# The row maxima of a softmax, two query tiles by one instruction

## The chip, the cores and the metric

The kernel runs on one core of a Trainium2 chip. The metric is the device time of one launch in microseconds (us), the median of three runs. The core has five engines that work side by side and meet through semaphores: TensorE (PE: matrix products), VectorE (DVE), ScalarE (ACT), GpSimd (POOL) and SyncE (SP, which issues the DMAs here). Matrix products land in PSUM, a memory of eight banks of 128 partitions by 512 float32 values.

## The reference, cut to what matters

Input is x with 16 batches of 512 tokens and 256 channels. Two layers follow each other, each with an attention and a feed-forward part added to the residual. The attention of the second layer, around which the change lies, has 16 heads of 16 channels:

```python
xn = _layernorm(x, axis=-1)
q, k, v = heads(xn @ Wq.T), heads(xn @ Wk.T), heads(xn @ Wv.T)      # (B, 16, 512, 16)
q = q * cos + _rotate_half_interleaved(q) * sin                      # k alike
attn = jnp.einsum('bhnd,bhmd->bhnm', q, k) * scale
attn = jax.nn.softmax(attn, axis=-1)
out = jnp.einsum('bhnm,bhmd->bhnd', attn, v)
x = x + out + _L1_ffn_ref(xn, ...)     # a soft decision tree: products of 8 levels of gates over 256 leaves
```

The first layer has an attention with one head of 256 channels and a gated feed-forward part whose activations and weights are rounded to FP4 in blocks of 16.

## The kernel before

**Batches and positions.** The program is a software pipeline over the 16 batches. A period has 64 positions; at each position every engine does, in a fixed order, what the tables give it. In one period the dense steps of batch p+1 (table DENSE, with the delays in LATER for the other engines) run beside the second layer's attention of batches p and p-1. The whole order is written out ahead, the middle periods are a loop over two periods, and the engines wait for each other by counting semaphores alone. The last period with maxima has no dense steps.

**Units.** A unit is one head and one tile of 128 queries (or keys), 64 of them to a batch. Unit u of the maxima stands at offset OFF_MAX + u = 16 + u from the batch's start, unit u of the exponentials at 42 + u; offsets from 64 on fall into the next period. So each position has one max unit and one exp unit, and each even position the product with V for two exp units (pv).

**The max unit** (max_unit, L692 on TensorE and L1144 on VectorE): one matmul of queries by all 512 keys fills one of two PSUM banks, MX[u % 2] (L697), and VectorE reduces it to the negated maximum of each row in negm (L1150). TensorE may fill unit u when unit u-2 has been read (max_read, L696).

**What becomes of the maxima.** When a group of four heads is done, GpSimd splits the 16 columns of negm into three bf16 parts (split_max, L1285), TensorE transposes them (turn_max, L720, at OFF_NM) into one of the two max banks, ScalarE copies them out (copy_max, L887), and a DMA puts them as three more rows under the queries QS (stack_max, L433). The exp matmul (L705) then gives scores with the maximum already taken off; its first unit of a group waits for that DMA (nm_stacked). ScalarE takes the exponentials (L880), and pv (L716) multiplies by V and by a column of ones. At the end of a group ScalarE copies PV to oT (L885), TensorE transposes it into a max bank (turn_out, L729, at OFF_FIN), and VectorE divides by the sums (normalise, L1153). Before, both transposes took the bank that was not filled at this position (turn_bank, L132).

**Order inside a position** on TensorE (period, L736): the max unit first, then the exp unit, then pv at even positions. At positions in MAX_LAST (L102), and right after an OFF_NM or OFF_FIN, the max unit comes behind pv instead: such a position is called late. Then the transposes, then the dense steps. At 40 and 41 TensorE has no dense step; at 38 it has D_half and D (L650, L655, twelve matmuls). On VectorE (L1162) the max read comes first at each position, then normalise, then the dense steps. At position 54 these are all levels of the leaf products (step leaf, L1073), at 56 and 57 the two halves of rope_k (L369 to L381), and at 58 the statistics of the next batch.

## Time and profile before

| What | us |
|---|---|
| median of three runs | 2455.1 |
| lowest and highest run | 2451.92, 2456.77 |
| span of the profiled execution, first to last instruction | 2448.5 |
| TensorE busy | 2216.3 |
| VectorE busy | 1742.8 |
| ScalarE busy | 1086.5 |
| GpSimd busy | 1044.4 |

The profile is of one execution; its own time is known only by its span, which leaves out what lies around the first and the last instruction. Busy time is the union of an engine's instructions. The matmuls overlap one another in the records: one of 512 columns is shown as about 0.38 us long, but in a row they start 0.22 us apart. The pv block of two units is four records that start within 0.5 us and hold TensorE for 0.97 us.

### The profile page before, as it was taken

The page shows a single profiled execution, that of the slowest core. Times are in us where ns is not written, and L with a number is a line of the kernel's source. Part 1 is how long each engine was busy: PE and PEld are TensorE (multiplying, and loading weights), DVE is VectorE, ACT ScalarE, POOL GpSimd, SP SyncE. Part 2 cuts the span into 40 slices and gives each one's busy share as a digit, 9 for nine tenths or more (in the row PEclk, how much of TensorE's full clock was granted, in tenths as well). Part 3 has the DMA queues.
Part 4 walks back from the last instruction along what each step waited for, and adds up shares of the span by engine and source line. Part 5 has one row for each costly group of instructions (what it writes and reads, how often), then busy time and mean ns, then how long its engine had stood idle before and what let it go on. Part 6 is the DMA issues. An engine that isn't in the chain of part 4 may idle for free.

```text
span 2448.5 us, 39294 instructions
## 1 busy us (share of the span) xinstructions
PE 2216.3 (91%) x11286; PEld 1280.7 (52%) x11286; DVE 1742.8 (71%) x3191; ACT 1086.5 (44%) x2108; POOL 1044.4 (43%) x1057
## 2 busy tenths in 40 slices
PE   4768999998989999998999989898998989999787
PEld 3656464554546455464645546464554646455311
DVE  8567767767776776877777677777768777776552
ACT  2222444444444444544445444544544444454444
POOL 3555534354443434444344454434345443434300
PEclk7979999999999999999999999999999999999899
DMA  3001000010010001001010100101001000100010
GB/s 98 1 19 37 27 29 31 27 45 23 21 38 30 33 28 36 29 22 38 29 36 27 36 26 25 35 30 38 28 25 35 26 33 29 40 27 25 27 46 10
DMA packets 84618, 76.04 MB, mean 31 GB/s; under 512 B 13489, under 2 KB 83888, under 8 KB 84400
## 3 DMA queue, kind: packets, MB, share of 16 engines
q1 hardware_dynamic: 84400, 73.39, 9.1%
q8 instruction: 106, 1.74, 0.3%
q14 instruction: 112, 0.92, 0.1%
HBM read 13.83 MB, written 8.39 MB: 9 GB/s over the span
## 4 chain that ended last, share of the span: by engine, by line
PE 67%; DVE 15%; issue 9%; ACT 4%; SPq 2%; POOL 2%; DMA 1%; DVEq 0%; ACTq 0%; POOLq 0%
PE pv L716 16%; PE dense L298 9%; PE dense L300 8%; PE dense L299 8%; PE max L697 8%; PE exp L705 6%; PE dense L650 3%; PE dense L655 3%; DVE negm L1150 3%; ACT pe_buf L880 2%; SPq L430 2%; DVE th L1073 2%; DVE xn L960 2%; PE dense L643 2%; PE dense L581 1%
## 5 line engine op out<-in xcount | busy, mean ns | idle before, releaser
L880 ACT ACTIVATE pe_buf<-exp 128x512 f32<-128x512 f32 x1024 | 601.8, 597 | 692.4 <-PE exp L705 690.5
L1150 DVE TENSOR_REDUCE negm<-max 128x1 f32<-128x512 f32 x1024 | 686.8, 684 | 306.8 <-PE max L697 295.6
L716 PE MATMUL pv<-pe_buf,V 128*17 128x512 f32 x2048 | 546.4, 613 | 26.7 <-ACT pe_buf L880 22.4
L697 PE MATMUL max<-KS,QS 96*128 96x512 bf16 x1024 | 380.6, 391 | 89.4 <-DVE negm L1150 85.3
L705 PE MATMUL exp<-QS,KS 99*128 99x512 bf16 x1024 | 398.5, 392 | 12.5 <-DMA QS<-nmT 12.5
L697 PEld LDWEIGHTS max<-KS,QS 96*128 96x128 bf16 x1024 | 94.1, 98 | 392.6 <-DVE negm L1150 176.1
L1203 POOL TENSOR_TENSOR hv<-hv,hc 128x704 f32<-128x704 f32 (+1 forms) x80 | 145.8, 1823 | 203.0 <-DVE hc L935 203.0
L298 PE MATMUL dense<-Wgu,qT 128*128 128x352 f32 x512 | 198.7, 388 | 1.8 <-DVE hv L1026 1.8
L1199 POOL TENSOR_TENSOR hv<-hv,rcp 128x704 f32<-128x704 f32 x64 | 88.9, 1389 | 238.5 <-DVE rcp L929 238.5
L716 PEld LDWEIGHTS pv<-pe_buf,V 128*17 128x17 f32 x2048 | 61.4, 96 | 227.0 <-ACT pe_buf L880 127.1
L705 PEld LDWEIGHTS exp<-QS,KS 99*128 99x128 bf16 x1024 | 100.7, 99 | 145.2 <-ACT pe_buf L880 65.6
L299 PE MATMUL dense<-Wgu,qT 128*128 128x352 f32 x512 | 165.2, 323 | 0.0
L300 PE MATMUL dense<-Wgu,qT 128*128 128x352 f32 x512 | 164.9, 322 | 0.0
L1205 POOL TENSOR_TENSOR hv<-hv,hc 128x704 f32<-128x704 f32 (+1 forms) x80 | 146.5, 1831 | 6.3
L1303 POOL TENSOR_TENSOR y<-y,fo 128x256 f32<-128x256 f32 x64 | 46.6, 729 | 230.7 <-DVE fo L1159 230.7
L1207 POOL TENSOR_TENSOR hv<-hv,scl 128x704 f32<-128x704 f32 (+1 forms) x80 | 119.8, 1498 | 6.3
L298 PEld LDWEIGHTS dense<-Wgu,qT 128*128 128x128 f32 x512 | 97.1, 190 | 35.3 <-issue 23.8
L835 ACT ACTIVATE th<-dense 128x352 f32<-128x352 f32 x128 | 59.4, 464 | 122.1 <-PE dense L300 122.1
L960 DVE TENSOR_SCALAR xn<-x,mv,rstd 128x256 f32<-128x256 f32 x128 | 102.7, 832 | 8.4 <-POOL rstd L1217 8.3
L650 PE MATMUL dense<-Wd,hT 128*128 128x256 f32 x384 | 99.1, 396 | 0.9 <-ACT hT L804 0.9
L1250 POOL TENSOR_TENSOR y<-x,bias 128x1024 f32<-128x1024 f32 x16 | 37.9, 2369 | 143.1 <-DMA out<-y 142.8
L299 PEld LDWEIGHTS dense<-Wgu,qT 128*128 128x128 f32 x512 | 96.9, 189 | 3.7
(219 smaller groups left out, 4490.4 us busy)
## 6 DMA issues: line engine op xcount, KB each, us to landing
QS<-parts SPq DMA_DIRECT2D x768, 32.0 KB
KS<-parts SPq DMA_DIRECT2D x768, 32.0 KB
x<-in_L_attn_x SPq DMA_DIRECT2D x16, 512.0 KB, 4.2
out<-y SPq DMA_DIRECT2D x16, 512.0 KB, 3.0
QS<-nmT SPq DMA_DIRECT2D x64, 12.0 KB
y<-in_L_attn_W_qkv SPq DMA_DIRECT2D x1, 768.0 KB, 7.9
pq<-in_L_ffn_w_down SPq DMA_DIRECT2D x1, 704.0 KB, 8.9
parts<-in_L_ffn_w_gate SPq DMA_DIRECT2D x1, 640.0 KB, 5.4
```

The source lines that it names most:

```text
L298: nc.tensor.matmul(out_, lhs[1], rhs[0], start=first, stop=False)
L299: nc.tensor.matmul(out_, lhs[0], rhs[1], start=False, stop=False)
L300: return nc.tensor.matmul(out_, lhs[0], rhs[0], start=False, stop=last)
L650: nc.tensor.matmul(o[:, 0:C], hT[:, j, :], Wd[:, j, :], start=(j == 0), stop=False)
L697: nc.tensor.matmul(MX[u % 2][:, :], QS[0:KDATA, h, t * P:(t + 1) * P], KS[0:KDATA, h, :], start=True, stop=True).then_inc(max_filled, 1)
L705: nc.tensor.matmul(EX[u % 2][:, :], KS[0:KALL, h, m * P:(m + 1) * P], QS[0:KALL, h, :], start=True, stop=True).then_inc(exp_filled, 1)
L716: last = nc.tensor.matmul(PV[q:q + D + 1, :], V1[:, par, m, h, :], pe_buf[:, v % NE, :], start=(m == 0), stop=(m == T - 1))
L880: nc.scalar.activation(pe_buf[:, u % NE, :], EX[u % 2][:, :], ACT.Exp, scale=D ** -0.5).then_inc(exp_done, 1)
L960: nc.vector.tensor_scalar(xn[:, t, :], x[:, t, :], mv[:, L, t, 0:1], rstd[:, L, t:t + 1], ALU.subtract, ALU.mult).then_inc(ln_done[L], 1)
L1150: nc.vector.tensor_reduce(negm[:, g % 2, t, h % HG:h % HG + 1], MX[u % 2][:, :], AX.X, ALU.max, negate=True)\
L1203: nc.gpsimd.tensor_tensor(v, v, c, ALU.add).then_inc(s["add"], 1)
L1205: nc.gpsimd.tensor_tensor(v, v, c, ALU.subtract).then_inc(s["sub"], 1)
```

## The change

The two max banks become one PSUM tensor MX of two banks. At each even position TensorE fills both, for query tiles t and t+1 of one head, and signals once; VectorE reduces both with one instruction of 128 partitions by 2 by 512 to two columns of negm; the counting goes by pairs, 32 to a batch (PAIRS). TensorE may fill a pair when the pair before it has been read. Odd positions have no max work. Since the transposes must now stand at odd positions and take the first bank, OFF_NM moves from 38 and 54 to 39 and 55. MAX_LAST is as before; its odd entries have no effect any more, and with OFF_NM also positions 40 and 56 are late.

```diff
--- before.py
+++ after.py
@@ -40,6 +40,7 @@
 LEVELS = (range(0, DEPTH - 2), (DEPTH - 2,), (DEPTH - 1,))
 NE = 4
 UNITS = H * T
+PAIRS = UNITS // 2
 
 Q_PART = (0, 0, 1, 1, 0, 2)
 K_PART = (0, 1, 0, 1, 2, 0)
@@ -95,7 +96,7 @@
 OFF_EXP = 42
 OFF_STACK = (2, 10, 29, 44)
 OFF_SPLIT = (33, 49, 64, 80)
-OFF_NM = (38, 54, 69, 87)
+OFF_NM = (39, 55, 69, 87)
 OFF_FIN = (59, 75, 91, 107)
 OFF_STORE = 109
 
@@ -127,11 +128,6 @@
 
     g, k = divmod(u, HG * T)
     return g * HG + k % HG, k // HG
-
-
-def turn_bank(off):
-
-    return (off - OFF_MAX + 1) % 2
 
 
 def wait_for(eng, sem, b, per_batch, k):
@@ -226,10 +222,10 @@
 
 
         bank = [ctx.enter_context(nc.psum_tensor(f"dense{i}", [P, SEQ], F32)) for i in range(NBANK)]
-        MX = [ctx.enter_context(nc.psum_tensor(f"max{i}", [P, SEQ], F32)) for i in range(2)]
+        MX = ctx.enter_context(nc.psum_tensor("max", [P, 2, SEQ], F32))
         EX = [ctx.enter_context(nc.psum_tensor(f"exp{i}", [P, SEQ], F32)) for i in range(2)]
         PV = ctx.enter_context(nc.psum_tensor("pv", [P, SEQ], F32))
-        every_bank = [*bank, *MX, *EX, PV]
+        every_bank = [*bank, MX[:, 0, :], MX[:, 1, :], *EX, PV]
 
 
         filled = [sem(f"filled{i}") for i in range(NBANK)]
@@ -689,13 +685,15 @@
                     last.then_inc(filled[BANK[step, i]], 1)
 
 
-            def max_unit(b, u):
+            def max_pair(b, u):
                 h, t = divmod(u, T)
                 if u % 16 == 0:
                     wait_for(pe, stacked, b, 16 * STACKS * NG, 16 * STACKS * (u // 16 + 1))
-                wait_for(pe, max_read, b, UNITS, u - 1)
-                nc.tensor.matmul(MX[u % 2][:, :], QS[0:KDATA, h, t * P:(t + 1) * P], KS[0:KDATA, h, :],
-                                 start=True, stop=True).then_inc(max_filled, 1)
+                wait_for(pe, max_read, b, PAIRS, u // 2)
+                for k in range(2):
+                    last = nc.tensor.matmul(MX[:, k, :], QS[0:KDATA, h, (t + k) * P:(t + k + 1) * P], KS[0:KDATA, h, :],
+                                            start=True, stop=True)
+                last.then_inc(max_filled, 1)
 
             def exp_unit(b, u):
                 h, m = exp_unit_of(u)
@@ -717,20 +715,20 @@
                                             start=(m == 0), stop=(m == T - 1))
                 last.then_inc(pv_done, 1)
 
-            def turn_max(b, g, units_b, units):
+            def turn_max(b, g, pairs_b, pairs):
                 wait_for(pe, nm_split, b, 4 * NG, 4 * (g + 1))
-                wait_for(pe, max_read, units_b, UNITS, units)
-                dst = MX[turn_bank(OFF_NM[g])][:, :].bitcast(BF16)
+                wait_for(pe, max_read, pairs_b, PAIRS, pairs)
+                dst = MX[:, 0, :].bitcast(BF16)
                 for t in range(T):
                     last = nc.tensor.transpose(dst[0:3 * HG, t * P:(t + 1) * P],
                                                nm[:, g % 2, t, :, :].rearrange("p i h -> p (i h)"), ident_bf[:, :])
                 last.then_inc(nm_turned, 1)
 
-            def turn_out(b, g, units_b, units):
+            def turn_out(b, g, pairs_b, pairs):
                 wait_for(pe, o_copied, b, NG, g + 1)
-                wait_for(pe, max_read, units_b, UNITS, units)
+                wait_for(pe, max_read, pairs_b, PAIRS, pairs)
                 for t in range(T):
-                    last = nc.tensor.transpose(MX[turn_bank(OFF_FIN[g])][:, t * P:(t + 1) * P], oT[:, t * P:(t + 1) * P], ident[:, :])
+                    last = nc.tensor.transpose(MX[:, 0, t * P:(t + 1) * P], oT[:, t * P:(t + 1) * P], ident[:, :])
                 last.then_inc(o_turned, 1)
 
             def period(p, lo, hi, has_dense, lead, par):
@@ -738,6 +736,8 @@
                     here = [(p - back, pos + back * POSITIONS, (par + back) % 2) for back in range(lo, hi + 1)]
 
                     def maxima():
+                        if pos % 2:
+                            return
                         for b, off, _ in here:
                             for g in range(NG):
                                 if off - 1 == OFF_NM[g]:
@@ -746,7 +746,7 @@
                                     wait_for(pe, o_read, b, NG, g + 1)
                         for b, off, _ in here:
                             if 0 <= off - OFF_MAX < UNITS:
-                                max_unit(b, off - OFF_MAX)
+                                max_pair(b, off - OFF_MAX)
 
 
                     late = pos in MAX_LAST or any(off - 1 in OFF_NM + OFF_FIN for b, off, _ in here)
@@ -763,7 +763,7 @@
                         maxima()
 
                     issued = pos - OFF_MAX
-                    ub, un = (p, issued) if issued > 0 and lo == 0 else (p - 1, min(issued + POSITIONS, UNITS))
+                    ub, un = (p, issued // 2 + 1) if issued > 0 and lo == 0 else (p - 1, min((issued + POSITIONS) // 2 + 1, PAIRS))
                     for b, off, _ in here:
                         for g in range(NG):
                             if off == OFF_NM[g]:
@@ -887,7 +887,7 @@
             def copy_max(b, g):
                 wait_for(act, nm_turned, b, NG, g + 1)
                 wait_for(act, nm_stacked, b, 16 * NG, 16 * g)
-                src = MX[turn_bank(OFF_NM[g])][:, :].bitcast(BF16)
+                src = MX[:, 0, :].bitcast(BF16)
                 nc.scalar.activation(nmT[:, :], src[0:3 * HG, 0:SEQ], ACT.Copy).then_inc(nm_copied, 1)
 
             def period(p, lo, hi, has_dense, lead, par):
@@ -1141,18 +1141,18 @@
                 dense(0, 0, step, i)
             evacuate(PREP_GU, len(PREP))
 
-            def max_unit(b, u):
+            def max_pair(b, u):
                 h, t = divmod(u, T)
                 g = h // HG
                 if u % 16 == 0:
                     wait_for(dve, nm_split, b, 4 * NG, 4 * (g - 1))
-                wait_for(dve, max_filled, b, UNITS, u + 1)
-                nc.vector.tensor_reduce(negm[:, g % 2, t, h % HG:h % HG + 1], MX[u % 2][:, :], AX.X, ALU.max, negate=True)\
+                wait_for(dve, max_filled, b, PAIRS, u // 2 + 1)
+                nc.vector.tensor_reduce(negm[:, g % 2, t:t + 2, h % HG], MX[:, :, :], AX.X, ALU.max, negate=True)\
                     .then_inc(max_read, 1)
 
             def normalise(b, g, par):
                 wait_for(dve, o_turned, b, NG, g + 1)
-                src = MX[turn_bank(OFF_FIN[g])][:, :].rearrange("p (t h r) -> p t h r", t=T, h=HG)
+                src = MX[:, 0, :].rearrange("p (t h r) -> p t h r", t=T, h=HG)
                 wait_for(dve, y_done, b, NG, g)
                 nc.vector.reciprocal(rs[:, :, :], src[:, :, :, D]).then_inc(o_recip, 1)
                 wait_for(dve, o_recip, b, NG, g + 1)
@@ -1166,8 +1166,8 @@
                             continue
                         b, off = p - back, pos + back * POSITIONS
                         mu = off - OFF_MAX
-                        if 0 <= mu < UNITS:
-                            max_unit(b, mu)
+                        if 0 <= mu < UNITS and mu % 2 == 0:
+                            max_pair(b, mu)
                     for back in range(2):
                         if not lo <= back <= hi:
                             continue
@@ -1285,7 +1285,7 @@
             def split_max(b, g):
 
                 s = g % 2
-                wait_apart(pool, passed[2], (max_read, b, UNITS, 16 * (g + 1)), (nm_turned, b, NG, g - 1))
+                wait_apart(pool, passed[2], (max_read, b, PAIRS, 8 * (g + 1)), (nm_turned, b, NG, g - 1))
                 nc.gpsimd.tensor_copy(nm[:, s, :, 0, :], negm[:, s, :, :]).then_inc(nm_split, 1)
                 wait_for(pool, nm_split, b, 4 * NG, 4 * g + 1)
                 nc.gpsimd.tensor_tensor(nmr[:, s, :, :], negm[:, s, :, :], nm[:, s, :, 0, :], ALU.subtract).then_inc(nm_split, 1)
```

On TensorE, in the loop's first period, from the pv block of position 38 to that of 40, before (exp, max and pv are the three matmuls of the units; max0 and max1 are the two banks; nm goes into a bank at turn_max):

```order
L716 MATMUL pv<-pe_buf,V1 17x512
L725 MATMUL max1<-ident_bf,nm 12x128 [waits max_read]
...
L650 MATMUL dense2<-Wd,hT 128x256 [waits read0]
...
L655 MATMUL dense2<-Wd,hT 128x256 [waits read1]
...
L705 MATMUL exp1<-QS,KS 128x512 [waits exp_done]
L697 MATMUL max1<-KS,QS 128x512 [waits max_read,nm_copied]
L697 MATMUL max0<-KS,QS 128x512 [waits max_read]
L705 MATMUL exp0<-QS,KS 128x512 [waits exp_done]
L716 MATMUL pv<-pe_buf,V1 17x512 [waits exp_done]
```

Here the transposes of nm stood at 38, ahead of the dense matmuls; a fill of each bank stands between the exp of 39 and that of 40. The same place after, from the dense matmuls of 38 to the second pair, that of 42:

```order
L651 MATMUL dense2<-Wd,hT 128x256 [waits read1]
...
L703 MATMUL exp1<-QS,KS 128x512 [waits exp_done]
L723 MATMUL max<-ident_bf,nm 12x128 [waits max_read]
...
L703 MATMUL exp0<-QS,KS 128x512 [waits exp_done]
L714 MATMUL pv<-pe_buf,V1 17x512 [waits exp_done]
...
L694 MATMUL max<-KS,QS 128x512 [waits max_read,nm_copied]
L694 MATMUL max<-KS,QS 128x512
L703 MATMUL exp1<-QS,KS 128x512 [waits exp_done]
L694 MATMUL max<-KS,QS 128x512 [waits max_read]
L694 MATMUL max<-KS,QS 128x512
```

The transposes moved behind the dense matmuls; between the pair of 40 and the pair of 42 stands one exp matmul. On VectorE around the leaf products, before (the reads of 53 and 54, then the first and last leaf products, then the read of 55):

```order
L1150 TENSOR_REDUCE negm<-max1 128x1 [waits max_filled]
L1150 TENSOR_REDUCE negm<-max0 128x1 [waits max_filled]
L1071 TENSOR_SCALAR th<-hc 128x4 [waits leaf,read2]
...
L1073 SCALAR_TENSOR_TENSOR hv<-hc,th 128x512 [waits leaf]
...
L1150 TENSOR_REDUCE negm<-max1 128x1 [waits max_filled]
```

And after, up to the pair that turn_out at 59 waits for:

```order
L1150 TENSOR_REDUCE negm<-max 128x2 [waits max_filled]
L1071 TENSOR_SCALAR th<-hc 128x4 [waits leaf,read2]
...
L1073 SCALAR_TENSOR_TENSOR hv<-hc,th 128x512 [waits leaf]
...
L1150 TENSOR_REDUCE negm<-max 128x2 [waits max_filled]
L365 TENSOR_TENSOR ebuf<-pq,cos 128x512 [waits part2]
...
L374 TENSOR_TENSOR pq<-pq,sin 128x512 [waits rope_k]
...
L1150 TENSOR_REDUCE negm<-max 128x2 [waits max_filled]
```

The read of unit 39 moved from behind the leaf products (position 55) to ahead of them (54), and the read between the two halves of rope_k is gone, into the pair of 56.

## Rows read from the trace of the kernel before

**Rows 1.** The page: busy time, share of the span and instructions of each engine.
```profile
PE 2216.3 (91%) x11286; PEld 1280.7 (52%) x11286; DVE 1742.8 (71%) x3191; ACT 1086.5 (44%) x2108; POOL 1044.4 (43%) x1057
```
**Rows 2.** Waits: who waited for whom, us in total, times, longest.
```profile
DVE negm L1150 <- PE max L697: 295.6, 313, 9.9
...
PE max L697 <- DVE negm L1150: 85.3, 37, 5.5
```
**Rows 3.** Groups: count, busy us, mean ns, idle before; last, the max matmul's starts.
```profile
L1150 DVE TENSOR_REDUCE negm<-max 128x1 f32<-128x512 f32 x1024 | 686.8, 684 | 306.8 <-PE max L697 295.6 <-issue 5.4 <-POOL nm L1295 3.4
...
L921 DVE TENSOR_REDUCE amax<-xn 128x64 f32<-128x1024 f32 x16 | 19.4, 1210 | 0.0
...
L697 PE MATMUL max<-KS,QS x1024: 376/382/634, 196.1 to 2411.9; 96*128 96x512 bf16 x171
```
**Rows 4.** Time line of TensorE, positions 38 to 42: start, length, what, idle before.
```profile
1381.94 1.46 PE L655 MATMUL dense<-Wd,hT 128*128 128x256 f32 x6
1383.24 0.38 PE L705 MATMUL exp<-QS,KS 99*128 99x512 bf16 x1
1383.46 0.60 PE L697 MATMUL max<-KS,QS 96*128 96x512 bf16 x2
1383.89 0.38 PE L705 MATMUL exp<-QS,KS 99*128 99x512 bf16 x1
1384.31 1.04 PE L716 MATMUL pv<-pe_buf,V 128*17 128x512 f32 x4
1385.28 0.39 PE L705 MATMUL exp<-QS,KS 99*128 99x512 bf16 x1
1385.51 0.79 PE L697 MATMUL max<-KS,QS 96*128 96x512 bf16 x2
1386.14 0.38 PE L705 MATMUL exp<-QS,KS 99*128 99x512 bf16 x1
```
**Rows 5.** Time line of ScalarE and SyncE: copy and DMA; then the tail's DMA.
```profile
1380.80 0.59 ACT L891 ACTIVATE nmT<-max 12x512 bf16<-12x512 bf16 x1 [1.28 <-PE max L725]
...
1381.63 0.76 SPq L436 DMA_DIRECT2D QS<-nmT  x1
...
2360.51 0.75 SPq L436 DMA_DIRECT2D QS<-nmT  x1
...
2362.70 0.39 PE L705 MATMUL exp<-QS,KS 99*128 99x512 bf16 x1 [1.24 <-DMA QS<-nmT]
```
**Rows 6.** Time line of VectorE, positions 54 to 58: reads, leaf products, rope.
```profile
1266.87 0.69 DVE L1150 TENSOR_REDUCE negm<-max 128x1 f32<-128x512 f32 x1 [2.19 <-PE max L697]
1267.48 0.55 DVE L1071 TENSOR_SCALAR th<-hc 128x4 f32<-128x4 f32 x2
...
1278.15 1.28 DVE L1150 TENSOR_REDUCE negm<-max 128x1 f32<-128x512 f32 x2
1279.35 0.68 DVE L369 TENSOR_TENSOR ebuf<-pq,cos 128x512 f32<-128x512 f32 x1
...
1281.27 0.69 DVE L1150 TENSOR_REDUCE negm<-max 128x1 f32<-128x512 f32 x1
...
1285.13 0.68 DVE L1150 TENSOR_REDUCE negm<-max 128x1 f32<-128x512 f32 x1
```
**Rows 7.** Time line of TensorE: the fill at 57 and turn_out at 59.
```profile
1278.89 0.39 PE L697 MATMUL max<-KS,QS 96*128 96x512 bf16 x1 [4.50 <-DVE negm L1150]
...
1285.87 0.66 PE L733 MATMUL max<-ident,oT 128*128 128x128 f32 x4 [1.17 <-DVE negm L1150]
```
**Rows 8.** Windows: length, busy of PE, PEld, DVE, ACT, POOL, clock, DMA, GB/s.
```profile
1274.00:1279.00 5.00, 0.50 (x5) 0.30 (x4) 4.90 (x9) 0.66 (x2) 1.68 (x2) 1.00 0.00 0
1279.00:1284.00 5.00, 5.00 (x20) 2.15 (x18) 4.96 (x7) 2.72 (x5) 3.21 (x2) 0.66 0.00 0
```
**Rows 9.** Time line of TensorE in the last period, positions 44 to 46.
```profile
2366.53 0.61 PE L697 MATMUL max<-KS,QS 96*128 96x512 bf16 x2
2366.97 0.38 PE L705 MATMUL exp<-QS,KS 99*128 99x512 bf16 x1
2367.70 0.39 PE L697 MATMUL max<-KS,QS 96*128 96x512 bf16 x1 [0.35 <-DVE negm L1150]
```

## The prediction

> **What bounds the kernel now.** I read the page first, then the waits, then the time line of one period of the loop. The page shows TensorE busy for 91% of the span and VectorE for 71% [rows 1]. Work is dealt out in positions, 64 to a batch, and the maxima cover the 1024 positions from 196.1 to 2411.9 us [rows 3], so a position lasts 2.16 us on average and a batch near 140 us. The waits say how the two engines meet: VectorE waits 295.6 us for maxima that TensorE has not yet filled, and TensorE waits 85.3 us for maxima that VectorE has not yet read, in only 37 waits, the longest 5.5 us [rows 2]. The second figure is what the change can give back. One place makes most of it: at position 57 of each period TensorE stands 4.50 us behind a VectorE that is busy with the leaf products [rows 7]. Everywhere else TensorE sets the pace, and VectorE's busy time is free. So halving the number of VectorE instructions is worth nothing by itself; what counts is when the two banks are filled and when they come free.
>
> **The new hand-over.** Before, unit u needed the read of u-2, and the units came one to a position, so TensorE could run a position ahead while VectorE read. Now both banks are filled at an even position, read by one instruction, and the next fill at the next even position needs that whole read. The reduce over 512 columns takes 684 ns [rows 3]. The one over 1024 is not in the trace. From below it is the next read's start in a chain of two, 1278.15 to 1279.35, thus 1.20 us [rows 6]; the nearest shape, the 128x1024 reduce out of SBUF, takes 1210 ns [rows 3]; the pair of two reads takes 1.28 us from first start to last end [rows 6]. I take 1.22 us. The columns alone are 1210 less 684, or 0.53 us for 512 [rows 3]. From the start of the second fill the next fill can come after 0.39 (its modelled length), 0.04 (to the read's start), 1.22 and 0.06 (the read that starts at 1278.15 lasts 0.68 and the fill is at 1278.89 [rows 6, 7]): 1.71 us. TensorE's own work between, from the second fill on, is 0.22 for that fill, 0.22 for each exp matmul, 1.07 from an exp matmul to the end of the pv block behind it (0.1 + 0.97), and the dense step, if there is one. With both positions "not late" the pv block lies between the two fills: 0.22 + 0.22 + 1.07 + 0.22 = 1.73 us even without a dense step, just enough. Where the first even position is late (fill behind pv) and the next is not, only 0.44 us and the dense steps are between.
>
> **Positions 38 to 42, the main term.** This is such a place: position 40 is late (it follows OFF_NM, now 39), 42 is not, and TensorE has no dense step at 40 or 41. In [rows 4] the run before is: exp at 1383.24 (position 39), two fills at 1383.46, exp 1383.89, pv 1384.31, exp 1385.28, two fills at 1385.51 (41 and 42), exp 1386.14. After: the second unit of 38 is filled early, so everything from there is 0.22 late and the exp of 39 is at 1383.46; the four transposes of turn_max now stand here; pv needs the exp of 39 through ScalarE, which in [rows 4] takes 1.07 us (1383.24 to 1384.31), so pv is at 1384.53 and ends at 1385.50; the pair of 40 follows at 1385.50 and 1385.72, the exp of 41 at 1385.94, and TensorE is free at 1386.16. The read ends so that the next fill may start at 1385.72 + 1.71 = 1387.43: a new wait of 1.27 us. The exp of 42 comes at 1387.87 instead of 1386.14, 1.73 later, of which 0.22 is a unit done ahead: 1.51 us lost per period. Bounds: 1.3 with a read of 1.05 (nothing but its columns), 1.7 with 1.28 and a VectorE that is not free at once.
>
> **OFF_NM from 38 to 39.** It moves the transposes behind the twelve dense matmuls of 38, which end near 1383.2 [rows 4]; before, the copy started at 1380.80 and the DMA at 1381.63, 0.24 after the copy's end, and the DMA took 2.19 us from issue to the exp that waited for it in the tail, 2360.51 to 2362.70 [rows 5]. After: the exp of 39 leaves ScalarE at about 1384.48, the copy at 1385.07, the DMA lands at 1385.07 + 0.24 + 2.19 = 1387.50. The exp of 42 needs it and comes at 1387.87. The wait for the read is the cover, by 0.37 us; if the read were fast, the DMA would hold the same exp until 1387.55 and the loss would still be 1.2 us. OFF_NM 54 to 55 costs nothing, its exp at 58 stands behind the leaf wait.
>
> **Three lost covers.** An odd fill that stood between an exp matmul and the thing that waits on ScalarE for it is gone at 4 and 48 (pv, where 3 and 47 were late) and at 11 (turn_out behind o_copied). Each is one fill, 0.22 us: 0.66 per period; 0 if something else waits longer there, 0.66 at most. The other even positions, late or not, have a dense step of at least 1.3 us or the 1.73 above; 50 has 0.88 us of transposes and may wait 0.4 us, which the wait for ScalarE there takes up.
>
> **The leaf products, positions 54 to 2.** Before: read of 38 at 1266.87, leaf products from 1267.5 to 1278.15, reads of 39 and 40, TensorE on at 1278.89, rope from 1279.35, a read at 1281.27, the read for turn_out at 1285.13, turn_out at 1285.87 after 1.17 us idle [rows 6, 7]. After: the pair 38, 39 is read ahead of the leaf products, 0.22 for the fill and 0.55 for the columns, so they start 0.77 later; then one pair read instead of two reads; TensorE goes on after the whole pair, about 1.25 later than before with the exp of 57 and one fill already done (0.44). Rope starts 0.77 late, the read inside it is gone (0.60), so the pair read that turn_out waits for starts 0.17 late and is 0.55 longer: turn_out 0.7 late. From there VectorE's next jobs are each 0.2 to 0.7 late, and the pair of position 0 waits for a read over both units of 62. I take +0.7 us per period. Low end -0.3: the first leaf products are 0.6 us each for a few columns while GpSimd works, and a later start may fall past that. High end +1.8: the 0.77, the 0.55 and the fill at 0 all stay. The idle of TensorE grows from 4.50 to some 5.4 us, and the clock granted behind it is 0.66 over 5 us [rows 8]; that it falls a second time is not in the sum.
>
> **Rules of the skill.** The Trainium skill (PSUM — Partial Sum Buffer, "Summary: rules for kernel authors") tells a reader of PSUM to work on a different bank from the one a matmul runs in. That speaks against this change: one instruction now holds both banks, which is the wait computed above; by the rule alone the loss is at every even position without cover. The Trainium skill (VectorE: DVE Perf Modes, "The TRN2 errata — SBUF-src ops pay a fixed extra latency per instruction") gives VectorE a fixed part of about 120 cycles for each PSUM source, an estimate of 0.125 us saved per pair, or 64 us of VectorE time over 512. The trace has only 0.07 of it in a chain (0.60 from start to start against 0.53 of columns), so it does not agree here, where reads stand back to back. By the skill's figure the leaf stretch with its six pairs would be 0.75 us shorter, 10 us in all.
>
> **Sum.** A full period: 1.51 + 0.66 + 0.7 = 2.9 us, 14 of them: 40. The last period has no dense steps, so each of its nine changes from late to not late costs the 1.27 instead of the 0.51 that it waits already (exp 2366.97, next fill 2367.70, 0.73 against 0.22) [rows 9]: 7 us, and two transposes a position later about 2. The first period about 1. Together 50 us on the span of 2448.5, or 2498.5. The runs' median, 2455.1, is 6.6 us over that span (execution around it, and the profile is one execution): 2505 us, 2.0% slower. TensorE's and VectorE's sequencers also get register instructions that the pv, exp and max waits shared before; they run under matmuls, and I count nothing.
>
> **Rivals.** (a) *Faster by relief of VectorE.* With the fill of 40 and 41 at 56, TensorE works on to 58 before it needs VectorE; if the leaf products start no later and the pair is read in 1.1 us, the 4.50 us and the 1.17 us shrink by about 2 us a period, 28 us, against 15 of lost cover: 2440. For it: VectorE is saturated there. Against: the pair read ahead of the leaf products pushes them out. (b) *No difference.* Read and DMA at 42 are covered, as would be if the transposes at 39 ran beside the matmuls, and the leaf stretch gains what the covers lose: 2455. Against: no dense step stands there. (c) *The leaf stretch costs in full*, 1.8, with a longer low clock, 0.5: 5 us a period with the rest, 70 and 10: 2530. (d) *The order is not what it says*: the rows of the order show the pair at 40 behind pv and the pair at 42 ahead of the exp, so I give it nothing.
>
> **How the numbers follow.** The forecast has 0.70, (a) 0.11, (b) 0.08, (c) 0.11. About 0.2% (5 us) is what a measurement tells from no change. Faster 0.11, same 0.08, slower 0.81. The low end 2462 takes in half of what a smaller leaf term allows and leaves (a) and (b) out; the high end is (c): 2462 to 2530.
>
> **What would show it.** In the profile after: fills waiting for the read at position 42, 1.2 to 1.3 us each, some 14 times, in a row "PE max from DVE negm" of 110 us or more; the pair reduce at 1.2 us; the leaf wait at 58, near 5.4 us; VectorE busy lower by 30 to 75 us with no gain. Wrong if the wait at 42 is under 0.5 us, if exp waits for the DMA there instead, or if the wait in the leaf stretch is under 4 us.

## The result: slower by 2.6%

| | before | after |
|---|---|---|
| median of four runs, us | 2453.8 | 2519.9 |
| lowest and highest | 2451.92, 2456.77 | 2510.12, 2521.43 |
| span of the profiled execution | 2448.5 | 2508.1 |

The ratio of the means is 1.0259, with a 95% interval of 1.0239 to 1.0279; that is 63 us, and the medians lie 66 apart. The page, the groups and the waits of the kernel after:

```profile
PE 2225.9 (89%) x11286; PEld 1280.1 (51%) x11286; DVE 1692.5 (67%) x2679; ACT 1085.9 (43%) x2108; POOL 1040.9 (42%) x1057
...
L1150 DVE TENSOR_REDUCE negm<-max 128x2 f32<-128x1024 f32 x512 | 625.6, 1222 | 356.6 <-PE max L694 345.7
...
DVE negm L1150 <- PE max L694: 345.7, 238, 4.6
...
PE max L694 <- DVE negm L1150: 135.4, 77, 6.7
...
PE pv L714 <- ACT pe_buf L880: 42.2, 79, 0.9
```

Against [rows 1 to 3]: VectorE is busy 50.3 us less and the profiled execution is 60 us longer. The relief turns up as longer idle time of VectorE before its reads (295.6 us before, 345.7 after), and TensorE waits 50 us more for VectorE (85.3, then 135.4), in twice as many waits. The pair read takes 1222 ns, against 684 for one of two.

The time line of TensorE, ScalarE and VectorE at positions 39 to 42 answers to [rows 4] (start, length, what, and in brackets the idle time before and who ended it):

```profile
1268.99 0.38 PE L703 MATMUL exp<-QS,KS 99*128 99x512 bf16 x1
...
1269.30 0.39 PE L723 MATMUL max<-ident_bf,nm 128*12 128x128 bf16 x4
1269.62 0.39 PE L703 MATMUL exp<-QS,KS 99*128 99x512 bf16 x1
...
1269.81 0.59 ACT L891 ACTIVATE nmT<-max 12x512 bf16<-12x512 bf16 x1 [3.81 <-PE max L723]
...
1270.30 1.05 ACT L880 ACTIVATE pe_buf<-exp 128x512 f32<-128x512 f32 x2
1270.64 0.76 SPq L432 DMA_DIRECT2D QS<-nmT  x1
...
1270.92 1.04 PE L714 MATMUL pv<-pe_buf,V 128*17 128x512 f32 x4 [0.91 <-ACT pe_buf L880]
1271.90 0.60 PE L694 MATMUL max<-KS,QS 96*128 96x512 bf16 x2
...
1272.34 0.38 PE L703 MATMUL exp<-QS,KS 99*128 99x512 bf16 x1
1272.54 1.23 DVE L1150 TENSOR_REDUCE negm<-max 128x2 f32<-128x1024 f32 x1 [2.13 <-PE max L694]
...
1273.83 0.60 PE L694 MATMUL max<-KS,QS 96*128 96x512 bf16 x2 [1.10 <-DVE negm L1150]
1274.27 0.38 PE L703 MATMUL exp<-QS,KS 99*128 99x512 bf16 x1
```

Two things stand here. The pair of 42 could be issued at 1272.56 (the exp of 1272.34 takes 0.22) and comes at 1273.83: 1.27 us of waiting for the read. And pv of position 40 comes 1.93 us after the exp of 39 (1268.99 to 1270.92), where [rows 4] had 1.07. ScalarE says why: it takes the copy of the turned maxima (L891, 1269.81) first, and the exponential of 39, whose scores had been ready earlier, stands behind it in the queue.

Each exp matmul of after can be set against the same one of before. The table gives what a period loses by place (place 42 is the exp matmul of position 42, against the exp before it), the mean over twelve batches, with a max fill that was done ahead counted at 0.22 us.

| where | forecast, us | measured, us |
|---|---|---|
| exp of 40 to 42 | 1.51 | 2.38 (0.42 + 0.88 + 1.07) |
| fills that no longer cover a wait for ScalarE, with the small rest | 0.66 (three) | 0.81 (some 0.22 each after 4, 11, 44, 48) |
| position 22 | not named | 0.41 |
| leaf and rope stretch, 56 to 3 | 0.7 | -0.03 |
| a full period | 2.9 | 3.57 |

First period 1.8 us (forecast 1), last two together 6.3 (the forecast had 9 for the last).

### The profile page after: what moved, and what is told of

It reads as the page before. It is cut to its first block, busy times and chain, and to the rows that moved or that the text cites. A ratio compares the mean times of both kernels' runs of the same rounds, so it can differ in the third digit from the quotient of the medians.

```text
span 2508.1 us, 38590 instructions
## 1 busy us (share of the span) xinstructions
PE 2225.9 (89%) x11286; PEld 1280.1 (51%) x11286; DVE 1692.5 (67%) x2679; ACT 1085.9 (43%) x2108; POOL 1040.9 (42%) x1057
## 4 chain that ended last, share of the span: by engine, by line
PE 70%; DVE 14%; issue 9%; ACT 4%; POOL 2%; SPq 1%; DMA 1%; DVEq 0%; ACTq 0%; POOLq 0%
PE pv L714 18%; PE max L694 10%; PE dense L294 9%; PE dense L295 8%; PE dense L296 8%; PE exp L703 7%; DVE negm L1150 4%; PE dense L646 3%; PE dense L651 3%; DVE xn L960 3%; ACT pe_buf L880 2%; DVE hv L1073 2%; PE dense L639 2%; DVE th L1073 1%; PE dense L577 1%
## 5 line engine op out<-in xcount | busy, mean ns | idle before, releaser
L1150 DVE TENSOR_REDUCE negm<-max 128x2 f32<-128x1024 f32 x512 | 625.6, 1222 | 356.6 <-PE max L694 345.7
L694 PE MATMUL max<-KS,QS 96*128 96x512 bf16 x1024 | 316.1, 391 | 136.1 <-DVE negm L1150 135.4
L703 PE MATMUL exp<-QS,KS 99*128 99x512 bf16 x1024 | 390.4, 389 | 8.1 <-DMA QS<-nmT 8.1
L694 PEld LDWEIGHTS max<-KS,QS 96*128 96x128 bf16 x1024 | 65.0, 98 | 400.0 <-issue 170.4
L294 PEld LDWEIGHTS dense<-Wgu,qT 128*128 128x128 f32 x512 | 97.3, 190 | 39.2 <-issue 23.8
L1215 POOL TENSOR_SCALAR veps<-mv 128x1 f32<-128x1 f32 (+1 forms) x80 | 18.1, 226 | 225.3 <-DVE mv L956 221.6
L885 ACT ACTIVATE oT<-pv 128x512 f32<-128x512 f32 x64 | 38.2, 597 | 167.8 <-PE pv L714 167.8
L960 DVE TENSOR_SCALAR xn<-x,mv,rstd 128x256 f32<-128x256 f32 x128 | 96.3, 791 | 20.9 <-POOL rstd L1217 20.9
L1073 DVE SCALAR_TENSOR_TENSOR hv<-hc,th 128x8 f32<-128x8 f32 (+3 forms) x128 | 102.8, 843 | 2.2
```

The costliest lines, as they stand in the source:

```text
L294: nc.tensor.matmul(out_, lhs[1], rhs[0], start=first, stop=False)
L694: last = nc.tensor.matmul(MX[:, k, :], QS[0:KDATA, h, (t + k) * P:(t + k + 1) * P], KS[0:KDATA, h, :], start=True, stop=True)
L703: nc.tensor.matmul(EX[u % 2][:, :], KS[0:KALL, h, m * P:(m + 1) * P], QS[0:KALL, h, :], start=True, stop=True).then_inc(exp_filled, 1)
L960: nc.vector.tensor_scalar(xn[:, t, :], x[:, t, :], mv[:, L, t, 0:1], rstd[:, L, t:t + 1], ALU.subtract, ALU.mult).then_inc(ln_done[L], 1)
L1073: ins = nc.vector.scalar_tensor_tensor(nxt[:, :, :, side], g, add, cur[:, :, 0:nodes], ALU.add, ALU.mult)
L1150: nc.vector.tensor_reduce(negm[:, g % 2, t:t + 2, h % HG], MX[:, :, :], AX.X, ALU.max, negate=True)\
```

## The experiments

Medians of four runs each unless said, beside runs of the kernel before on the same chip (medians 2450.2 to 2452.7). Differences between two changed kernels are taken from their ratios (0.001 is 2.45 us), since they ran on different occasions; each has an uncertainty of some 5 us.

| label | edit | us | ratio to before, 95% |
|---|---|---|---|
| e1_exp_first | exponentials ahead of the copy | 2504.0 | 1.0214 (1.0197 to 1.0231) |
| e2_turn37 | e1, transposes at 37 | 2481.4 | 1.0127 (1.0110 to 1.0144) |
| e3_single_nm39 | before, transposes at 39, 55 | 2469.4 | 1.0075 (1.0058 to 1.0092) |
| e4_pair_two_reads | pairs filled, two reads | 2498.9 | 1.0198 (1.0181 to 1.0215) |
| e5_part0_later | after, GpSimd's additions later | 2500.8 | 1.0198 (1.0181 to 1.0215) |
| e7_half_columns | after, half the columns read | 2485.7 | 1.0138 (1.0121 to 1.0155) |
| e8_magic37 | e2, h_magic earlier | 2493.6 | 1.0173 (1.0156 to 1.0190) |
| e9_magic37_early | e8, fewer late positions | 2491.6 | 1.0158 (1.0138 to 1.0179) |
| e10_before_store_first | before, last stack at 46 | 2443.5 (nine runs) | 0.9971 (0.9961 to 0.9981) |
| e11_pair_all | e8, e5's edit, stack at 46 | 2467.0 | 1.0069 (1.0047 to 1.0091) |
| e12_rope_after_leaf | e10, GpSimd held | 2433.9 | 0.9941 (0.9919 to 0.9962) |
| e13_pair_rope_after_leaf | e11, GpSimd held | 2488.2 | 1.0153 (1.0135 to 1.0172) |

### The step that was missed: the order on ScalarE

```diff
 # ScalarE, at each position
-for b, off in both batches: exp_unit; copy_max
+for b, off in both batches: exp_unit
+for b, off in both batches: copy_max
```

> Edit: the changed kernel, but at each position ScalarE takes the exponentials of both batches in hand before it copies the transposed maxima. In the profile of the changed kernel the copy at position 39 stands ahead of the exponential of the batch before, so pv at 40 starts 1.93 us after the exp matmul of 39 instead of 1.07. Theory A (the order on ScalarE cost 0.86 us a period that the prediction left out): pv at 40 is back at about 1.07, positions 38 to 42 lose 1.5 us a period instead of 2.38, the whole is 12 us faster than the changed kernel, about 2508, and the waits of pv for ScalarE fall from 42 us to about 30. The wait for the read at 42 stays at 1.1 to 1.3 us. Theory B (the DMA of the turned maxima follows the copy, so what pv gives back is taken by a wait of exp 42 for the DMA): exp waits for the DMA rise from 8 us by 10 and the time stays within 3 us of 2520.

Measured: 2504.0, by the ratios 11 us under after. pv follows the exp of 39 at 1.07 us again (1265.33 to 1266.40):

```profile
1265.33 0.38 PE L703 MATMUL exp<-QS,KS 99*128 99x512 bf16 x1
...
1265.75 0.60 ACT L880 ACTIVATE pe_buf<-exp 128x512 f32<-128x512 f32 x1 [3.40 <-PE exp L703]
...
1266.24 0.57 ACT L891 ACTIVATE nmT<-max 12x512 bf16<-12x512 bf16 x1
...
1266.40 1.04 PE L714 MATMUL pv<-pe_buf,V 128*17 128x512 f32 x4
...
1267.37 0.61 PE L694 MATMUL max<-KS,QS 96*128 96x512 bf16 x2
```

Exp by exp, position 41 gives back 0.86 us a period, the figure of theory A, and 42 keeps its 1.07. Places 40 to 42 now lose 1.51 us against before, which is the forecast's figure: the order on ScalarE was all that was missing from that term. Place 58 takes 0.45 of the gain again; the leaf products take 12.0 us in this trace and 11.6 in after (see the leaf section below). So the profiled executions differ by only 5.3 us (2502.8 and 2508.1), about half of what the ratios give, as the one of after was faster than its other runs. Exp waits 8.0 us for the DMA in all, 8.1 in after, so B falls. This is the first cause, and the one that the forecast left out.

### How much is the move, the grouping and the merged instruction

```diff
 # e3, in the kernel before
-OFF_NM = (38, 54, 69, 87)
+OFF_NM = (39, 55, 69, 87)
```

> Edit: the kernel before, with one tile per bank in turns, and only the transposes of the maxima moved from 38 and 54 to 39 and 55. Theory A (the move alone costs part of it: the late place of position 40 and the copy on ScalarE ahead of the exponential): 0.9 to 1.3 us a period, 12 to 18 us slower than before, 2466 to 2473. Theory B (only the pairing costs): 2454 to 2458, no difference from before. Above 2475 the move would be the larger half of the whole loss of 65 us.

Measured: 2469.4, a ratio of 1.0075: 18 us over before, within theory A's 2466 to 2473. The same two marks stand in its trace: pv at 40 has 0.91 us idle behind ScalarE, and a fill behind it waits for a read, though only 0.35 us. Places 40 to 42 cost 1.63 us a period, the whole 1.25.

```profile
1249.66 0.59 ACT L891 ACTIVATE nmT<-max 12x512 bf16<-12x512 bf16 x1 [4.02 <-PE max L725]
1250.15 1.05 ACT L880 ACTIVATE pe_buf<-exp 128x512 f32<-128x512 f32 x2
...
1250.77 1.04 PE L716 MATMUL pv<-pe_buf,V 128*17 128x512 f32 x4 [0.91 <-ACT pe_buf L880]
...
1252.92 0.39 PE L697 MATMUL max<-KS,QS 96*128 96x512 bf16 x1 [0.35 <-DVE negm L1150]
```

```diff
 # e4, in the kernel after: a bank is filled when it has been read, and read by itself
 for k in range(2):
+    wait_for(pe, max_read, b, UNITS, u + k - 1)
     matmul(MX[:, k, :], ...)                                  # TensorE
-tensor_reduce(negm[:, g % 2, t:t + 2, h % HG], MX[:, :, :])   # VectorE
+for k in range(2): tensor_reduce(negm[:, g % 2, t + k, ...], MX[:, k, :])
```

> Edit: the changed kernel, but the two banks filled at an even position are read by two instructions of 512 columns, each bank signalled for itself, and TensorE may fill a bank again when that bank has been read. Theory A (what costs is that two units are handed over at one position; the merged instruction is a small part): the first read ends 0.6 us sooner than the merged one, so at 42 the first bank is free 0.6 us sooner but the second one only 0.1 us later than now; the exp of 42 stands behind both, so the time is within 8 us of the changed kernel, 2512 to 2522, with VectorE busy higher by 30 to 50 us. Theory B (the merged instruction, which holds both banks until its end, makes the loss): at least half of the 65 us comes back, under 2490.

Measured: 2498.9, 15 us under after (the profiled spans, 2493.0 and 2508.1, differ as much), with VectorE 28.5 us busier (1721.0). Both theories miss: A allowed 8 us, B wanted half of the loss. Place 42 gives back 0.37 us and place 58 0.48. A had left out that the first fill and its 0.22 us, and at 57 and 58 the work behind it, go on while the second bank is still read. So of the 63 us (2.59%), in this order: 18 for the transposes at 39 (e3), 30 more for filling two banks at one position (e3 to e4), and 15 for the merged instruction that gives both back at its end (e4 to after). The parts need not add up in another order.

```diff
 # e7: the maxima of the other half of the keys are left out
-MX[:, :, :]
+MX[:, :, 0:SEQ // 2]
```

> Edit: the changed kernel, with the pair reduced over 256 of each bank's 512 columns; the maxima of the other half of the keys are left out. Theory A (the length of the read is what TensorE waits for at 42, at 50 and in the leaf stretch): the instruction takes 0.69 us instead of 1.22, the wait at 42 falls by 0.53 a period and the one at 50 is gone, and of the pair reads of the leaf and rope stretch one or two stand on the path; 1.4 to 2.5 us a period, 20 to 35 us faster than the changed kernel, 2485 to 2500. Theory B (the order and the signal are what costs, not the length): the wait at 42 stays above 1.1 us in start to start and the time above 2512.

Measured: 2485.7, 30 us under after. The read takes 689 ns, place 42 gives back 0.53 us as theory A had it (50 its 0.39 too, but 51 makes that good in either kernel), and position 22 its 0.41: that loss is VectorE, late by a pair read, with the products that TensorE waits for. The trace sums to 1.37 us a period; another 4 us lie ahead of the first exp.

### The transposes ahead of the dense work

```diff
-OFF_NM = (39, 55, 69, 87)
+OFF_NM = (37, 55, 69, 87)   # and e1's order
```

> Edit: as the run before, and the transposes of the maxima of the first group are moved from position 39 to 37, ahead of the twelve dense matmuls of position 38 (so position 40 is no longer a late one and its pair is filled ahead of exp and pv). Theory A (where the transposes stand is what costs: they make 40 late and put the hand-over of both banks into a stretch without dense work): the wait for the read at 42 falls below 0.2 us a period, the row of waits of TensorE for VectorE's negm falls from 135 us by 15 to 20 us, and the whole is 2.4 us a period, 33 us, faster than the changed kernel, about 2487. Theory B (the pair itself costs wherever it stands): the wait turns up again at 40 or 42 and the time stays above 2500.

Measured: 2481.4, 32 us under after, as theory A had it, but by another way. Places 40 to 42 lose 0.18 instead of 2.38; 38 loses 0.42, and 43 and 44 lose 2.06 by a new wait, which is theory B's. What made up for it is 58, 3.8 us a period shorter than in e1, of which 60 takes 1.4 back; neither theory had this. Rows of e2 on VectorE, GpSimd's step named as releaser, and turn_out at 43:

```profile
1249.76 1.23 DVE L1153 TENSOR_REDUCE negm<-max 128x2 f32<-128x1024 f32 x1 [2.55 <-PE max L694]
...
1250.90 0.52 DVE L936 TENSOR_SCALAR hc<-hv 128x704 uint32<-128x704 uint32 x1
...
1257.81 0.41 DVE L963 TENSOR_SCALAR xn<-x,mv,rstd 128x256 f32<-128x256 f32 x1 [2.19 <-POOL rstd L1220]
1258.14 1.22 DVE L1153 TENSOR_REDUCE negm<-max 128x2 f32<-128x1024 f32 x1
...
1259.42 0.66 PE L731 MATMUL max<-ident,oT 128*128 128x128 f32 x4 [1.33 <-DVE negm L1153]
```

The new wait comes about so: the read of 38 waits for a late fill, h_magic (L936) stands behind it, GpSimd's three steps and its rstd follow, and at 1257.81 VectorE is held by rstd with the read of 42 queued behind.

```diff
-    "vector": {("g", 7): 1,
+    "vector": {("h_magic", 3): -1, ("g", 7): 1,
```

> Edit: the kernel with the transposes at 37 and the exponentials first (2481 us), and VectorE's part of h_magic of tile 3 (L936, L938) at the end of position 37 instead of behind the pair read of 38. In the trace of that kernel these two stand behind the read of 38, which waits 2.55 us for its late fill; GpSimd's three steps, the rstd of ln1 and VectorE's ln1_apply follow from them, and the read of pair 42 stands behind ln1_apply, for which turn_out at 43 waits 1.5 us. Theory A (the wait at 43 comes down that chain): h_magic starts 2.5 us sooner, the wait at 43 is gone, 1.5 us a period, 20 us: 2458 to 2465. Theory B (the pair read itself holds turn_out there): the wait stays above 1 us and the time is within 5 us of 2481.

Measured: 2493.6, 11 us slower than e2. The chain was right: places 43 and 44 give back 2.06 us a period. But 58 takes 3.56 back (59 takes 0.67 more and 60 gives 1.37), so the total went against both theories. What changed there is GpSimd's place: its rope products begin 2.0 us ahead of the leaf products in e2, and at the same time as them in e8 (means over 13 batches); that TensorE's wait at 43, which holds up the leaf products and not GpSimd, makes this difference is argued. The next section shows what that does.

> Edit: the run before, and MAX_LAST cut to its even positions without 4 and 48, so that these two fill the pair ahead of the wait of pv for ScalarE. Theory A (the two lost covers): 0.22 us a period each, 6 us, so 4 to 9 us under the run before. Theory B (the fill ahead of exp makes exp and then pv later by as much): no difference from the run before, within 2 us.

```diff
-MAX_LAST = (3, 4, 5, ..., 47, 48, 49, ..., 61, 63,)
+MAX_LAST = (12, 14, 20, 22, 24, 30, 32, 52, 56,)
```

Measured: 2491.6, within 4 us of e8 with intervals that overlap, which alone can't tell theory B from the low end of A. Exp by exp it is B: place 5 gives 0.33 us and place 6 takes 0.30 again, and the two profiled spans are equal within 0.3 us.

### The leaf products and GpSimd

In the trace of after VectorE's leaf products and GpSimd's work end together, one small product or pair of them to one instruction of GpSimd:

```profile
1301.12 1.29 POOL L368 TENSOR_TENSOR ebuf<-ebuf,parts 128x512 f32<-128x512 f32 x1
1301.17 1.35 DVE L1073 SCALAR_TENSOR_TENSOR th<-hc,hv 128x16 f32<-128x16 f32 x2
1302.48 1.27 POOL L374 TENSOR_TENSOR pq<-pq,sin 128x512 f32<-128x512 f32 x1
1302.56 1.34 DVE L1073 SCALAR_TENSOR_TENSOR hv<-hc,th 128x32 f32<-128x32 f32 x2
...
1307.58 2.25 DVE L1073 SCALAR_TENSOR_TENSOR hv<-hc,th 128x512 f32<-128x512 f32 x2
1307.74 1.54 POOL L1258 TENSOR_TENSOR ebuf<-ebuf,parts 128x512 f32<-128x512 f32 x1 [1.35 <-ACT parts L868]
...
1311.03 1.03 PE L694 MATMUL max<-KS,QS 96*128 96x512 bf16 x2 [4.82 <-DVE negm L1150]
```

The last two rows of VectorE and GpSimd are what the change did: the exp of 57 now runs ahead of the long wait, ScalarE comes to L868 sooner, and GpSimd's L1258 meets the end of the leaf products, where before it met the rope products. What that cost the leaf products it saved the rope products behind them. VectorE's product of pq by cos stood beside GpSimd's L1260 before and stands alone after (first row before, second after):

```profile
L379 DVE TENSOR_TENSOR pq<-pq,cos 128x512 f32<-128x512 f32 x16 | 25.5, 1592 | 0.0
L375 DVE TENSOR_TENSOR pq<-pq,cos 128x512 f32<-128x512 f32 x16 | 10.9, 684 | 0.0
```

With the sine product ahead of it (1021 ns before, 692 after) that is 1.2 us a batch, against 0.6 that the leaf products grew by. Mean over 14 batches of the time of the leaf products (first start to last end) and of GpSimd's work beside them, in eight of the kernels:

| kernel | beside GpSimd, us | leaf products, us |
|---|---|---|
| e12 | 0.0 | 4.2 |
| e2 | 5.8 | 8.7 |
| e5 | 7.7 | 10.2 |
| e10 | 8.0 | 10.3 |
| before | 8.6 | 11.0 |
| after | 10.0 | 11.6 |
| e8 | 10.2 | 11.7 |
| e7 | 10.8 | 12.3 |

```diff
-    "scalar": {("S0", 1): 1,
+    "scalar": {("part0", 0): 1, ("S0", 1): 1,
```

> Edit: the changed kernel, with ScalarE's copies of the rope halves (part0 of tile 0, L868) one position later, so that GpSimd's additions L1258 and L1260 stand beside the rope products again, as before the change, and not beside the end of the leaf products. Theory A (the leaf products of VectorE are slower while GpSimd works beside them, and the change moved GpSimd's work there): the 8-column group of the leaf products falls from 843 ns mean to near the 704 of the kernel before, the wait at position 58 falls from 5.8 to 4.8 us on average, and what rope then loses is as much or less: 2505 to 2518 us. Theory B (where GpSimd stands makes no difference to VectorE): 843 ns stays and the time is within 4 us of 2520.

Measured: 2500.8, 15 us under after, a little more than theory A allowed. The 8-column group is at 702 ns (843 in after) and place 58 gives back 1.49 us, of which 59 takes 0.4. B falls.

```diff
 # before, SyncE issues the store at 45 ahead of the 24 transfers of the last stack
-OFF_STACK = (2, 10, 29, 44)
+OFF_STACK = (2, 10, 29, 46)
```

> Edit: the kernel before, with single units, and only OFF_STACK of the last group moved from 44 to 46, so that SyncE issues the store of y (position 45) ahead of the 24 transfers of that stack and not behind them. In the trace of before the store is issued at 1262.55, behind the stack; GpSimd's y = x + bias (L1250) waits for it until 1265.56 (142.8 us in 14 batches) and then holds up GpSimd's rope products, which stand beside VectorE's leaf products from 1267.9 to 1275.8. Over the kernels run so far the leaf products take 8.7 us with 5.8 of GpSimd's work beside them, and 12.3 with 10.8: 0.73 us for each us. Theory A (GpSimd's work beside the leaf products makes them long, and with them the wait of TensorE): the rope products start some 2 us sooner, bounded by ScalarE's pq at 1265.8, the leaf products are 1.4 us shorter in each batch, and the whole is 15 to 20 us faster than before, 2432 to 2438. Theory B (the leaf products are slow for a reason of their own, or the wait moves to turn_out at 59): no difference, 2450 to 2455.

Measured: 2443.5, faster than before by 0.3%, 7 us, less than half of what A wanted. y = x + bias runs 10 us earlier, and GpSimd's wait for the store is gone. But the leaf products moved up as well: counted from their start the rope products begin 0.8 us behind, as before on average, and 8.0 us of GpSimd's work still stand beside them; only y = x + bias, which had reached 0.9 us into them, is gone.

> Edit: pairs, with the transposes at 37, the exponentials first and h_magic of tile 3 on VectorE at 37 (the kernel that took 2494 us), and with it the copies of the rope halves a position later and the last stack at 46. Theory A (these two take GpSimd's work off the leaf products, and add up): 13 us as alone on the changed kernel, and 15 to 20 for the stack: 2460 to 2466, still slower than before. Theory B (what is won there turns up as another wait, as it did when h_magic was moved): above 2480. Below 2452 the pair would be as good as single units.

Measured: 2467.0, 25 us under e8. This is 1 us outside theory A's range and far from theory B's, though A's parts don't hold (the stack gave 7 us to single units, not 15 to 20). The pair is still 0.7% slower than the kernel before, and 1% slower than e10 with the same stack.

```diff
 elif step == "rope_q":
+    wait_for(pool, leaf, b, 2 * DEPTH - 1, 2 * DEPTH - 1)
     rope_even(pool, nc.gpsimd, b, 0, rope_q)
```

> Edit: the kernel with single units and the store first (2443.5 us), and GpSimd's six rope products wait until the leaf products of VectorE are done. In the run before they started 0.8 us behind the first leaf product, bounded by ScalarE's pq, and stood beside 8.0 of the 10.3 us of the leaf products. Single leaf products of 128x64 take 214 ns with GpSimd idle and 1250 ns beside it, those of 128x512 689 ns in either case here. Theory A (each of VectorE's products waits until an instruction of GpSimd that is under way ends): the leaf products of a batch take 5 to 6 us instead of 10.3, VectorE's rope products double to some 1.4 us each and cost 3 to 4 of the 5 us again; the wait of TensorE at 57 goes from 4.1 us to near nothing, the one of turn_out at 59 grows from 1.4 to 3 or 4; net 1 to 2 us a period, 2415 to 2432. Theory B (they are slow for their small size or for their dependence on each other): 10 us as before, the rope products later by 9 us, and ScalarE's parts behind them late: slower than before.

Measured: 2433.9, faster than before by 0.6%, 7 us under e10, and 2 us outside theory A's range on its slow side. The leaf products take 4.2 us; VectorE's six rope products take 8.5 us together against 5.4 in e10. Rows of e12, groups first (the profile names ScalarE's pq for the 14.06 us before L369; the wait that ends there is the new one, for the leaf products):

```profile
L1073 DVE SCALAR_TENSOR_TENSOR hv<-hc,th 128x8 f32<-128x8 f32 (+3 forms) x128 | 37.3, 333 | 2.2
L370 DVE TENSOR_TENSOR parts<-pq,sin 128x512 f32<-128x512 f32 x16 | 28.0, 1752 | 0.0
...
1257.03 0.27 DVE L1073 SCALAR_TENSOR_TENSOR th<-hc,hv 128x16 f32<-128x16 f32 x2
...
1261.09 1.28 POOL L369 TENSOR_TENSOR ebuf<-pq,cos 128x512 f32<-128x512 f32 x1 [14.06 <-ACT pq L804]
...
1262.00 0.69 DVE L1150 TENSOR_REDUCE negm<-max 128x1 f32<-128x512 f32 x1 [0.72 <-PE max L697]
1262.32 1.29 POOL L370 TENSOR_TENSOR parts<-pq,sin 128x512 f32<-128x512 f32 x1
1262.61 1.55 DVE L369 TENSOR_TENSOR ebuf<-pq,cos 128x512 f32<-128x512 f32 x1
...
1272.24 1.12 PE L733 MATMUL max<-ident,oT 128*128 128x128 f32 x4 [3.67 <-DVE negm L1150]
```

The pair of 16-column products takes 0.27 us with GpSimd idle, where after shows 1.35 beside it; the rope product L370 goes from 681 ns (e10) to 1752; a max read out of PSUM, beside the same instructions of GpSimd, keeps its 0.69. The trace agrees with the Trainium skill (SBUF — State Buffer, "Who interferes with whom"): a VectorE instruction with two inputs in SBUF contends with a GpSimd instruction that reads SBUF, through ports that one of the two holds at a time. Most of TensorE's wait is not gone but moved, from 57 (4.1 us in e10) to turn_out at 59 (3.67 idle).

> Edit: the same wait of GpSimd in the best kernel with pairs (2467 us). Theory A: the wait at 58 falls from some 4.4 us to near nothing and turn_out at 59 waits 3 us or more, behind a read that is 0.55 us longer than with single units: 1 to 2 us a period, 2440 to 2455, and still 15 to 25 us behind the single units with the same edits. Theory B: as above, slower than 2467.

Measured: 2488.2, 21 us slower than e11: theory A had the sign wrong. 57 to 59 give back 6.15 us a period, turn_out takes 6.7, most of it in a single wait for a read (78.6 us in 15 waits, the longest 5.4). The traces of the four kernels say where that goes. Means over 13 periods:

| kernel | first leaf product to turn_out, us | turn_out to the exp of 63, us | mean granted clock there |
|---|---|---|---|
| e10, single units | 18.03 | 8.59 | 1.00 |
| e12, GpSimd held | 15.75 | 10.33 | 0.80 |
| e11, pairs | 17.05 | 8.55 | 1.00 |
| e13, GpSimd held | 16.32 | 10.64 | 0.80 |

Holding GpSimd brings turn_out sooner in both, by 2.3 us with single units and by 0.7 with pairs, where e5's edit had taken a part already and the last read is 0.55 us longer. But the stretch behind turn_out grows by 1.7 and 2.1 us. It has the same matmuls in both kernels of a pair, and TensorE waits 0.15 us in it in e10 and not at all in the other three; what differs is the granted clock. One period of e11, then the same of e13. The rows with two times and a colon are windows over the stretch, with the busy time of TensorE, its weight loads, VectorE, ScalarE and GpSimd and then the granted clock; the last row of each is a pv block in it:

```profile
1435.13:1443.72 8.59, 8.59 (x45) 5.15 (x44) 7.49 (x15) 7.02 (x15) 8.51 (x9) 1.00 0.01 3
1436.81 1.04 PE L714 MATMUL pv<-pe_buf,V 128*17 128x512 f32 x4
...
1443.60 1.12 PE L731 MATMUL max<-ident,oT 128*128 128x128 f32 x4 [5.33 <-DVE negm L1153]
1443.60:1454.54 10.94, 10.94 (x43) 6.37 (x44) 7.48 (x16) 5.98 (x11) 8.91 (x10) 0.77 0.01 2
1446.78 1.90 PE L714 MATMUL pv<-pe_buf,V 128*17 128x512 f32 x4
```

In e10 and e11 the granted clock falls to its lower level (1.2 GHz, of 2.4) behind the wait at 57 or 58 and is back before turn_out, while turn_out waits for VectorE in any case. In e12 and e13 the long idle time stands right ahead of turn_out, and the lower clock falls on work that nothing hides. So e12 keeps 0.5 us a period of its gain and e13 loses 1.4, 19 us over 14 periods. No run changed the clock by itself.

## Why the prediction was right, and where not

The forecast was 2505 with a range of 2462 to 2530; the time is 2519.9. The sign and the main place were right, two terms were short, one was missing, one was too large, and a behaviour that decides the leaf stretch was not in it. That the total missed by only 15 us is partly luck: the 0.73 us too many in the leaf stretch offset half of the 1.43 too few elsewhere, 10 us over 14 periods.

- **The read takes 1.22 us.** Measured 1222 ns. The fixed part that a merged read saves was put at 0.07 in a chain. Where two reads follow each other it is 0.06 (e4, 654.8 us of busy time in that group against 625.6, over 512); where they stood apart it is 0.12 (686.8 us in [rows 3] against 625.6). By the Trainium skill (VectorE: DVE Perf Modes, "The TRN2 errata — SBUF-src ops pay a fixed extra latency per instruction") it was an estimate of 0.125, which the second figure agrees with, and I held it to the wrong row. It changes VectorE's busy time, not the end.
- **The wait at 42, 1.27 us.** Measured 1.26 to 1.27 in every period, and e7 takes 0.53 off it by halving the columns.
- **Positions 38 to 42, 1.51 us: the step that failed.** It took the exp of 39 through ScalarE at 1.07 us, as in [rows 4], and its paragraph on OFF_NM has the copy leave ScalarE behind that exponential. The order in the code is the other one: the copy of the newer batch stands first and waits for transposes that TensorE issues after that exp, so it takes 1.93 us. The term measures 2.38. With the order that the forecast assumed (e1) it measures 1.51, its very figure.
- **The DMA.** Exp waits for it 8.1 us in all, in before 12.5: hidden, as forecast.
- **Three lost covers, 0.66.** Measured 0.81: the one behind position 44 was not named.
- **Position 22, 0.41,** was not named. I had taken VectorE's lateness as free outside the leaf stretch; e7 shows that it is the length of the read.
- **The leaf stretch, +0.7.** The wait is at 58 as forecast, 4.82 to 6.70 us against some 5.4, but the stretch costs nothing net (-0.03). GpSimd was not counted: its additions moved from beside the rope products to beside the leaf products, which cost 0.6 us there and saved 1.2 behind them. And that GpSimd's work beside small products sets their length was visible ahead (0.6 us for a few columns was remarked on and used as a margin only). e5 shows that 15 us of the result hang on where GpSimd's additions fall.
- **The sum.** 0.67 us a period too little is 9.4 of the 9.6 us by which the span missed; the rest of the loop and the first period were 2.9 short, and the last 2.7 too much. The other 5.2 us: the median lies 11.8 over the profiled span, where I took before's 6.6. The profiled execution was the fastest of the four, and what separates it from the others is open.
- **The rivals.** (a) asked for leaf products that start no later and a gain of 2 us a period, which is not there. (b) fails with e2: with dense work behind the transposes the wait at 42 is covered, but a chain over GpSimd takes its place. (c), 2530 by a leaf stretch in full, comes close to the time, but its cause is not there: that stretch costs nothing net, and the mean granted clock of the profiled execution is 0.962 before and 0.963 after, so the lower clock did not last longer. Its terms, 70 and 10 us, also add up to 2535 and not 2530.
- **The range.** The low end follows from none of the terms: with each at its lower bound (1.3, 0 and -0.3 us a period) the sum is 2479, not 2462.
- By the Trainium skill (PSUM — Partial Sum Buffer, "Summary: rules for kernel authors"), a reader of PSUM should be in another bank than the running matmul. In e4 TensorE fills one bank while VectorE reads the other, as that rule has it, and this is worth 15 us, a quarter of the loss. In after the semaphores keep TensorE out of both banks until the read has ended; no run here reads a bank under a matmul.

## What to carry to other kernels

Where one engine fills and another drains, merging two reads saves the reader's time (50 us here) and costs the filler its slack: look first at which of the two has time to spare. When a step is moved by one position, write down the order of every engine's queue at the new position, with the older batch's work in it; here the copy stood ahead of the exponential that mattered. Look also at what stands behind a wait that you move: in e13 it was work that then ran at the lower clock. And ask of every VectorE instruction with two SBUF operands what GpSimd does at that moment.

## What was not expected of the hardware

- VectorE's products of 8 to 64 columns take 0.24 to 0.36 us in pairs with GpSimd idle (e12) and mostly 1.2 to 1.35 us beside an elementwise instruction of GpSimd (after), ending about when that one ends; a pair that meets two of them takes up to 2.5. Large products are not spared: the last pair, of 512 columns, takes 1.29 us alone (e12) and 2.25 beside L1258 in the rows of after above, though the expectation of e12 had them at 689 ns in either case. Over the kernels of the table the leaf products lengthen by 0.75 us for each us of GpSimd's work beside them ((12.3 - 4.2) / 10.8, e12 to e7). Read it as a size and not as the proof, as a longer stretch also meets more of GpSimd's work; the proof is e12, which took that work away.
- GpSimd is slowed as well: L372 takes 1.59 us in e12 beside VectorE's rope products, and 1.29 beside small ones (L368 in after, the same step).
- A read out of PSUM shows none of it: 0.69 us in both.
